# adaLN block with SSM and FP4 feed-forward on one core: where VectorE's scan products, scans and splits stand among the chunks, and the later places of the last tiles' transposes

### Which function is being tuned?

```python
mod = (_silu(c) @ wmod).reshape(4, 6, 1, -1)             # sa, ca, ga, sb, cb, gb
h = _layernorm(x) * (1 + ca) + sa
# first half: gate, scan along time, and a term with the mean over time
g = sigmoid(einsum('btd,ed->bte', h, gate_w) + gate_b);  u_g = h * g
d_eff = d + mean_t(u_g) @ d_lr_u @ d_lr_v / 4            # rank 4
s = G * cumsum(b * u_g / G_safe, axis=1)                 # G = cumprod(tanh(a)) along time
x = x + ga * (c * s + d_eff * u_g)
# second half: a gated feed-forward with FP4 weights, 512 -> 2 x 1408 -> 512
h = _layernorm(x) * (1 + cb) + sb
gate_up = einsum('bsh,oh->bso', h, dequant(gate_up_packed, gate_up_scales))
y = einsum('bsi,hi->bsh', silu(gate) * up, dequant(down_packed, down_scales))
x = x + gb * y / sqrt(mean(y * y) + 1e-6)
```

### Which lines change?

In tiles with a gate (n up to 11) the four `scan_tail` calls, which stood two at the end of chunk 2 and two at the end of chunk 3, stand one at the end of chunk 1, one at the end of chunk 2, one ahead of the last `add_parts` of chunk 3 and one behind it. Where a sequence ends (j of 3) they stand, one ahead of each of the last two `add_parts` of chunk 3, and two at its end. `scan_mul` on ScalarE moves to match, `gated(m, 3)` goes behind `add_parts(q, 3)` of chunk 2, and `split_h(m, 3)` goes ahead of `split_x(n, 2)` in chunk 0. In the last four tiles the scans stand in chunks 0, 1, 3 and 4, the products in 3, 4 and 5, and `y_T`, the statistics, the norm and the first transposes for the feed-forward come one to two chunks later.

```diff
@@ ScalarE, step @@
+                late = not with_a
...
-                    if with_p and i in (7, 8):
-                        h_evac(r, 2 * i - 14, apb)
+                    if with_p and i in ((9, 10) if late else (7, 8)):
+                        h_evac(r, 2 * i - (17 if late else 14), apb)
...
-                        if i in (2, 3):
-                            scan_mul(r, 2 * i - 4)
-                            scan_mul(r, 2 * i - 3)
-                        if i in (5, 6):
-                            norm_p(r, 2 * i - 10)
-                            norm_p(r, 2 * i - 9)
-                        if i in (7, 8):
-                            h_evac(r, 2 * i - 13, apb)
+                        if with_a and n % TPB < TPB - 1 and i in (1, 2):
+                            scan_mul(r, 2 * i - 2)
+                            scan_mul(r, 2 * i - 1)
+                        if with_a and n % TPB == TPB - 1 and i == 3:
+                            scan_mul(r, 0)
+                            scan_mul(r, 1)
+                            scan_mul(r, 2)
+                            scan_mul(r, 3)
+                        if not with_a and i in (1, 2, 4, 5):
+                            scan_mul(r, {1: 0, 2: 1, 4: 2, 5: 3}[i])
+                        if i in ((7, 8) if late else (5, 6)):
+                            norm_p(r, 2 * i - (14 if late else 10))
+                            norm_p(r, 2 * i - (13 if late else 9))
+                        if i in ((8, 9) if late else (7, 8)):
+                            h_evac(r, 2 * i - (16 if late else 13), apb)
@@ VectorE, step @@
-                    if i == 0 and n:
-                        split_x(n, 2)
                     if n and with_a and i == 0:
                         split_h(m, 3)
                     if i == 0 and n:
+                        split_x(n, 2)
+                    if i == 0 and n and with_a:
                         split_x(n, 3)
-                    if with_p and i == 1:
+                    if with_p and i == 1 and not late:
                         scan(r, 2)
                         scan(r, 3)
...
-                    if with_p and i in (4, 5):
-                        add_x(r, 2 * i - 8, apb)
+                    if with_p and i in ((6, 7) if late else (4, 5)):
+                        add_x(r, 2 * i - (12 if late else 8), apb)
                     add_parts(q, 1)
...
+                    if n and i == 0 and late:
+                        split_x(n, 3)
...
+                    if with_p and with_a and i == 3 and j == TPB - 1:
+                        scan_tail(r, 0)
                     add_parts(q, 2)
...
+                    if with_p and with_a and i == 3:
+                        scan_tail(r, 1 if j == TPB - 1 else 2)
                     add_parts(q, 3)
+                    if with_a and i == 2 and j < TPB - 1:
+                        gated(m, 3, j)
...
-                    if with_p:
-                        if i == 2:
+                    if with_p and not late:
+                        if i == 1:
                             keep_carry(r, 3)
-                            scan_tail(r, 0)
-                            scan_tail(r, 1)
-                        if i == 3:
+                        if i in (1, 2) and j < TPB - 1:
+                            scan_tail(r, i - 1)
+                        if i == 3 and j < TPB - 1:
+                            scan_tail(r, 3)
+                        if i == 3 and j == TPB - 1:
                             scan_tail(r, 2)
                             scan_tail(r, 3)
+                    if with_p and late:
+                        if i in (0, 1, 3, 4):
+                            e = {0: 0, 1: 1, 3: 2, 4: 3}[i]
+                            scan(r, e)
+                            keep_carry(r, e)
+                        if i in (3, 4):
+                            scan_tail(r, i - 3)
+                        if i == 5:
+                            scan_tail(r, 2)
+                            scan_tail(r, 3)
@@ TensorE, step @@
-                    if with_p and i in (4, 5):
-                        y_T(bk, r, 2 * i - 8)
-                    if with_p and i in (7, 8):
-                        h_T(bk, r, 2 * i - 14)
+                    if with_p and i in ((6, 7) if late else (4, 5)):
+                        y_T(bk, r, 2 * i - (12 if late else 8))
+                    if with_p and i in ((9, 10) if late else (7, 8)):
+                        h_T(bk, r, 2 * i - (17 if late else 14))
...
-                    if with_p and i in (7, 8):
-                        h_T(bk, r, 2 * i - 13)
+                    if with_p and i in ((8, 9) if late else (7, 8)):
+                        h_T(bk, r, 2 * i - (16 if late else 13))
```

More of the change, by code:

```diff
@@ L589, in step @@
                     if n + 1 < NT:
-                        if i == 4:
+                        if i == (4 if n + TPB < NT else 6):
                             rstd_p(n + 1, 0, 2)
-                        if i == 5:
+                        if i == (5 if n + TPB < NT else 7):
                             rstd_p(n + 1, 2, 4)
@@ L1122, in step @@
                         gated(m, 1, j)
-                    if with_a and i == 2:
+                    if with_a and i == 2 and j == TPB - 1:
                         gated(m, 3, j)
-                        if j == TPB - 1:
-                            u_total(m)
+                        u_total(m)
                     if n and i == 2:
                         final(n - 1, 2)
-                    if with_p and i in (4, 5):
-                        add_x(r, 2 * i - 8, apb)
+                    if with_p and i in ((6, 7) if late else (4, 5)):
+                        add_x(r, 2 * i - (12 if late else 8), apb)
                     add_parts(q, 1)
-                    if with_p and i in (4, 5):
-                        stats_p(r, 2 * i - 8)
+                    if with_p and i in ((6, 7) if late else (4, 5)):
+                        stats_p(r, 2 * i - (12 if late else 8))
+                    if n and i == 0 and late:
+                        split_x(n, 3)
                     if with_p and i == NCH - 1:
                         split_x(r, 0)
+                    if with_p and with_a and i == 3 and j == TPB - 1:
+                        scan_tail(r, 0)
                     add_parts(q, 2)
@@ L1141, in step @@
                         final(n - 1, 3)
-                    if with_p and i == 0:
+                    if with_p and i == 0 and not late:
                         scan(r, 0)
                         scan(r, 1)
-                    if with_p and i == 1:
+                    if with_p and i == 1 and not late:
                         keep_carry(r, 0)
@@ L1148, in step @@
                         keep_carry(r, 2)
-                    if with_p and i in (4, 5):
-                        add_x(r, 2 * i - 7, apb)
+                    if with_p and i in ((6, 7) if late else (4, 5)):
+                        add_x(r, 2 * i - (11 if late else 7), apb)
                     if with_a and i in (0, 1):
@@ L1154, in step @@
                         split_x(r, 1)
+                    if with_p and with_a and i == 3:
+                        scan_tail(r, 1 if j == TPB - 1 else 2)
                     add_parts(q, 3)
+                    if with_a and i == 2 and j < TPB - 1:
+                        gated(m, 3, j)
                     if with_a and i == 2 and j == TPB - 1:
                         new_coef(bt + 1, apb)
-                    if with_p:
-                        if i == 2:
+                    if with_p and not late:
+                        if i == 1:
                             keep_carry(r, 3)
-                            scan_tail(r, 0)
-                            scan_tail(r, 1)
-                        if i == 3:
+                        if i in (1, 2) and j < TPB - 1:
[3 more added lines that the diff above has]
+                        if i == 3 and j == TPB - 1:
                             scan_tail(r, 2)
                             scan_tail(r, 3)
[L1166 to L1169, removed]
+                    if with_p and late:
[8 more added lines that the diff above has]
+                            scan_tail(r, 3)
+                    if with_p:
+                        if i in ((6, 7) if late else (4, 5)):
+                            s0 = 2 * i - (12 if late else 8)
+                            stats_p(r, s0 + 1)
+                            aggr_p(r, s0)
+                            aggr_p(r, s0 + 1)
                     if with_next:
@@ L1402, in step @@
                         low_rank(bk, bt + 1)
-                    if with_p and i in (4, 5):
-                        y_T(bk, r, 2 * i - 7)
-                    if with_p and i in (7, 8):
-                        h_T(bk, r, 2 * i - 13)
+                    if with_p and i in ((6, 7) if late else (4, 5)):
+                        y_T(bk, r, 2 * i - (11 if late else 7))
+                    if with_p and i in ((8, 9) if late else (7, 8)):
```

(1 more changed line is left out.)

### What did one profiled run look like?

The page is one execution under the profiler, slowest core; times in us unless marked ns, Lnnn a source line. Parts: engine busy times, 40 slices in busy tenths (PEclk is TensorE's granted clock), DMA queues, the critical chain, the costliest instruction groups (busy, mean ns, idle before and its releaser), DMA issues.

```text
span 1616.4 us, 21991 instructions
## 1 busy us (share of the span) xinstructions
PE 1488.5 (92%) x6674; PEld 1153.1 (71%) x6674; DVE 1266.7 (78%) x1998; ACT 858.6 (53%) x1452; POOL 720.5 (45%) x795
## 2 busy tenths in 40 slices
PE   6786399999999999999999999999999989898997
PEld 2343278777777878777777878777777777777785
DVE  2336477988888797988888797989888797979764
ACT  3462636555564746555564746555564454555543
POOL 3102334453635454453634454453535354545454
PEclk9998599999999999999999999999999999999999
DMA  7414120222323040322313040322312121212010
GB/s 197 137 59 147 53 78 27 87 96 72 112 59 117 20 149 21 105 86 72 111 59 121 18 149 21 112 78 72 112 59 99 41 90 40 98 33 100 25 53 26
DMA packets 79263, 129.85 MB, mean 80 GB/s; under 512 B 15773, under 2 KB 17693, under 8 KB 79145
## 3 DMA queue, kind: packets, MB, share of 16 engines
q1 hardware_dynamic: 79144, 128.45, 24.6%
HBM read 78.08 MB, written 50.34 MB: 79 GB/s over the span
## 4 chain that ended last, share of the span: by engine, by line
PE 65%; DVE 10%; issue 10%; ACT 2%; POOL 0%; DVEq 0%; POOLq 0%; ACTq 0%
PE y_ps L1280 8%; PE y_ps L1282 8%; PE y_ps L1281 8%; PE bank L1267 5%; PE up_ps L1267 5%; PE gate_ps L1267 5%; PE bank L1268 5%; PE up_ps L1268 5%; PE gate_ps L1268 5%; PE bank L1215 3%; DVE gate_sum L1001 3%; DVE chan_p L952 3%; PE bank L1220 2%; PE bank L1238 2%; DVE up_sum L1001 2%
## 5 line engine op out<-in xcount | busy, mean ns | idle before, releaser
L540 POOL TENSOR_TENSOR up_sum<-up_sum,gate_sum 128x512 f32<-128x512 f32 x176 | 264.5, 1503 | 357.3 <-ACT gate_sum L712 357.0
L547 POOL TENSOR_TENSOR h<-up_sum,h 128x512 fp32r<-128x512 f32 x176 | 230.1, 1307 | 143.0 <-ACT h L718 143.0
L1280 PE MATMUL y_ps<-dn_w,h 128*128 128x512 f32 x704 | 276.2, 392 | 2.6 <-POOL h L547 1.2
L1282 PE MATMUL y_ps<-dn_w,h 128*128 128x512 f32 x704 | 275.5, 391 | 0.0
L1281 PE MATMUL y_ps<-dn_w,h 128*128 128x512 f32 x704 | 275.1, 391 | 0.0
L712 ACT ACTIVATE gate_sum<-gate_sum 128x512 f32<-128x512 f32 x176 | 110.8, 630 | 277.0 <-DVE gate_sum L1001 276.2
L1267 PE MATMUL gate_ps<-ffn_x,gu_w 128*128 128x512 f32 x470 | 191.8, 408 | 7.2 <-DVE gate_sum L1001 4.8
L1267 PE MATMUL up_ps<-ffn_x,gu_w 128*128 128x512 f32 x469 | 190.9, 407 | 7.5 <-DVE gate_sum L1001 5.5
L1267 PE MATMUL bank<-ffn_x,gu_w 128*128 128x512 f32 x469 | 191.3, 408 | 6.6 <-DVE gate_sum L1001 4.4
L1001 DVE SCALAR_TENSOR_TENSOR gate_sum<-bank,gu_scale,gate_sum 128x512 f32<-128x512 f32 x176 | 131.2, 745 | 72.9 <-PE bank L1268 72.6
L718 ACT ACTIVATE h<-up_sum 128x512 fp32r<-128x512 f32 x176 | 111.1, 631 | 138.0 <-POOL up_sum L540 137.8
(11 more groups left out here) (135 smaller groups left out, 2764.5 us busy)
## 6 DMA issues: line engine op xcount, KB each, us to landing
rows<-in_L_attn_u_dram SPq DMA_DIRECT2D x64, 256.0 KB, 3.9
ug_scratch<-ugo SPq DMA_DIRECT2D x64, 256.0 KB, 2.4
chan_p<-ug_scratch SPq DMA_DIRECT2D x64, 256.0 KB, 3.2
xb<-in_L_attn_u_dram SPq DMA_DIRECT2D x64, 256.0 KB, 3.7
xnew_scratch<-xb SPq DMA_DIRECT2D x64, 256.0 KB, 2.0
xb<-xnew_scratch SPq DMA_DIRECT2D x32, 256.0 KB, 4.6
fin<-xnew_scratch SPq DMA_DIRECT2D x32, 256.0 KB, 4.9
out_dram<-xb SPq DMA_DIRECT2D x32, 256.0 KB, 2.0
```

Of the source, the lines that this page charges most:

```text
L540: nc.gpsimd.tensor_tensor(Tu[:, q % 2, :], Tu[:, q % 2, :], Tg[:, q % 2, :], ALU.mult).then_inc(S_["h_ok"], 1)
L547: nc.gpsimd.tensor_tensor(H2[:, q % 2, :], Tu[:, q % 2, :], H1[:, q % 2, :].bitcast(F32), ALU.subtract).then_inc(S_["h2_ok"], 1)
L1280: nc.tensor.matmul(yps[s][:, :], H1[:, q % 2, rows_], V1[:, i, :], start=(i == 0), stop=False)
L1282: nc.tensor.matmul(yps[s][:, :], H2[:, q % 2, rows_], V1[:, i, :], start=False, stop=(i == NCH - 1)).then_inc(S_["d_mm"], 1)
```

### How fast was the old version?

| | |
|---|---|
| median of three runs | 1625.05 us |
| the profiled execution's own time | 1619.29 us |
| its span in the trace | 1616.4 us |
| TensorE busy | 1488.5 us (92% of the span) |
| VectorE busy | 1266.7 us (78%) |
| ScalarE busy | 858.6 us (53%) |
| GpSimd busy | 720.5 us (45%) |
| TensorE's share of the chain that ended last | 65% |
| VectorE's share of it | 10% |
| `add_parts`, one product of it (L1001), mean | 741 to 746 ns |

### What did the forecast say?

TensorE bounds the kernel, and only its idle time can be won. Terms of 10 + 1 + 12 = 23 us, less about 4 for new short waits, gave a likeliest time of 1606 us, range 1600 to 1614.

### What happened to the run time?

Faster: a run takes 0.67% less time than it did.

The changed kernel takes 1612.17 us (median of four runs, 1611.09 to 1615.65) where the kernel before takes 1625.22 us (four runs, 1624.34 to 1626.07). The ratio is 0.9933, with a 95% interval from 0.9920 to 0.9945: faster, by 13 us in the medians and by 11 us by the ratio. The forecast was 19 us.

The account below looks back on a forecast made before the run.

Parts of the forecast that it names:

- The products of the scan, 10 us: In nine tiles with a gate, the first transpose back loses nearly all its wait: 9 x 1.1 = 10 us.
- The strongest rival: Product ahead of PSUM emptying stalls 1.2 us in twelve tiles, late norms delay transposes: about 1631 us (chance of slower 0.03).
- The ends of sequences, nothing or up to 1 us lost in each: In the three tiles where a sequence ends, all four products stay in chunk 3: nothing, or up to 1 us lost each.
- The order of the splits, 1 us: Splits put in order let the gate start without its wait of 2.4 us in ten places; counted as 1 us.
- The last tiles, 12 us won: Last tiles: scans spread from chunks 0 and 1, transposes later, idle from 5.2 to 1 us: 3 tiles x 4 = 12 us.
- 4 us for such waits: Taken off the whole sum for new short waits: norms against the later transposes, ScalarE's products in chunk 3; about 4 us.

### Why was the prediction partly right and partly wrong?

The main cause of the faster time is in the tiles that have a gate, in two small moves of VectorE's work. With the scan's products put back to pairs there, the kernel took 1624.02 us; with the two splits at a tile's start put back in their old order, 1622.23 us; the changed kernel takes 1612.17 us and the kernel before 1625.22 us. So each is worth 10 to 12 us when it is taken out alone. The new places in the last four tiles cost 4 to 6 us of that: put into the kernel before by themselves they gave 1628.90 us against 1623.65, and without them the changed kernel took 1606.47 us. From the kernel with the last tiles' part alone to the changed one, both moves, with the one at the ends of sequences, are worth 16 to 17 us together, less than the two taken out one by one add up to; the lengths in the traces give 10 and 8.6 us.

- **What bounds the kernel.** The prediction said that only TensorE's idle time can be won. Right for what was won: each gain is a stall of TensorE that goes. Of what was lost, the falls of the clock are another kind, in which TensorE is busy and slower.
- **The products of the scan, 10 us.** The prediction expected the first transpose back to lose its wait in nine tiles, because one product fewer stands behind the last emptying of chunk 3. Right in place and size: chunk 4 fell from 8.71 to 7.59 us in each of them, 10.1 us, TensorE's wait for that product fell from 18.4 us in 14 places to 8.6 in 6, and setting it back cost 11.9 us. The strongest rival, that a product ahead of the emptying of a PSUM bank stalls TensorE by 1.2 us, didn't come: chunk 3 takes 6.52 us for 6.44 (0.5 us over the nine tiles).
- **The ends of sequences, nothing or up to 1 us lost in each.** Right as far as the times can show: with these tiles set back the kernel took 1613.19 us, no difference from 1612.17 that the runs can tell. The stall of 1.5 us in chunk 3 moved into chunk 4, as one of 1.07. Together the two chunks take 17.3 us before and 17.0 after, but where the clock fell, 18.3 and 19.8 us: more than the 1 us that was allowed, from a fall that the prediction didn't have.
- **The order of the splits, 1 us.** The prediction had TensorE's wait for the gate's split go, and it went; but that is not what was won, and the term was mis-sized by a factor of almost ten: 8.6 us by the lengths of chunks 0 and 1 in eleven tiles, 10.1 us by the run that set the order back. The price came from the list of waits (2.4 us), which shows 0.24 us at a place where the starts of the matmuls lose 0.5, and nothing of the 0.25 us a tile that is lost behind it. The cause was inside VectorE's instructions: with the old order each of VectorE's two splits for the feed-forward took 1.78 us at this place (in tile 5), with the new one 0.68, and the five splits in a row 5.3 and 3.1 us. The difference each time is one of GpSimd's products, 1.3 us alone, that runs inside VectorE's instruction. The page's totals had a trace of it, as VectorE's busy time fell by 21 us with no instruction removed and GpSimd's rose by 28. The Trainium skill, page "SBUF — State Buffer", section "SBUF: two separate sides", says of the port pair that VectorE and GpSimd share: "The shared pair is an **exclusive lock**, not a bandwidth split", and that the one that starts first has it for the whole instruction while the other waits. The trace agrees: 1.78 us is 0.68 and most of a 1.3 us product. Two tiles of the kernel with the scan's products set back show that this makes the time, and not the wait for the gate's split: they had the new order and no such wait, but the product got in there too, TensorE stood at the next PSUM bank instead, and chunk 0 took 12.77 us for 12.12. Why the new order nearly always keeps the product out isn't shown.
- **The last tiles, 12 us won.** Wrong in sign: 4 to 6 us lost. The step that failed is the one from "VectorE has too much work in chunks 0 and 1" to "spread it and 1 us of idle is left". The relief came (chunk 1 fell from 9.6 to 6.4 us), but the prediction didn't follow what waits at the new places. Of the 5.2 us of idle that it counted there, 1.2 were in chunk 4, the first transpose back waiting for two products in a row, which the spreading doesn't touch. Two products still stand in a row at the end of the chunk ahead of the first transpose back, so its 1.2 us stayed; chunk 2 got 0.9 us longer as VectorE waits there for GpSimd's row scale; and a transpose in the middle of chunk 8 had to wait for two norms of ScalarE that take 2.25 us and had not been priced: 2.2 us a tile. The sum had 4 us for such waits in the whole kernel. Nor is that transpose the one fault: with it and its fellows a place later, chunk 8 fell from 9.0 to 6.4 us, chunk 10 grew from 7.5 to 9.9, and the kernel took 1610.72 us, no difference that can be shown. At both places that were tried, these transposes meet a wait of about the same cost.
- **The clock.** The prediction took the granted clock as given. In the profiled execution of the changed kernel it fell to half at four places, in or just behind the second of two stalls of TensorE. A fall of 3.4 us lengthened its stretch by 1.2 to 1.6 us and the one of 6.8 us by 2.8, about 7 us in all. Two of the four are part of the last tiles' loss (84.4 and 84.3 us with a fall, 82.8 without), two are at ends of sequences.

The forecast of 19 us for a measured 11 to 13 was so near only because two errors of opposite sign met: beside the 10 us that held, 1 us was 9 to 10, won by another mechanism than the one named, and 12 us were a loss of 4 to 6. That nearness is luck.

### What carries over to other kernels?

Before work is moved to a later place, list for the new place what it waits for and what waits for it, with the length of each from the trace; a stage with too much work is only half of the sum. Where VectorE and GpSimd both work on SBUF, compare the shortest, median and longest time of one instruction (0.68, 1.37 and 1.78 us for VectorE's split in the kernel before): where they differ, the other engine may be inside it, and another order may be worth more than the waits listed. Price a wait from the starts of the matmuls around it and not from the list alone: here 0.24 us listed were 0.5. Where executions of one kernel scatter, compare lengths of tiles within the traces: here equal tiles agree within 0.1 us while the start of the first one moves by 6 us.

### What did the runs show of the hardware that was not expected?

The granted clock can fall after stalls that are short. In chunk 4 of tile 3 of the changed kernel TensorE stood 1.07 us, worked for 1.4 us and stood 1.65 us, and the clock was at half (1.2 GHz) in the stretch from 510 to 514 us. The kernel before has a stall of 1.53 and one of 1.66 us in the same tile, but 7.7 us from start to start, and its clock stayed at full speed. The same pair of stalls doesn't always do it. Counted over the traces:

| place | executions of the place | falls |
|---|---|---|
| chunk 4 at a sequence's end, stalls close together (five kernels) | 15 | 8 |
| the same, stalls a chunk apart (three kernels) | 9 | 0 |
| chunk 8 or 9 of tiles 12 to 14, with the transpose in the middle of chunk 8 (five kernels) | 15 | 8 |
| chunk 10 of the same tiles, with these transposes a place later (one kernel) | 3 | 1 |
| the same tiles as in the kernel before (two kernels) | 6 | 0 |

Chunk 4 takes 10.51 us without a fall, 11.76 to 12.12 with one of 3.4 us and 13.29 with one of 6.8 us. That is part of why executions of these kernels scatter by several microseconds; what decides a single case stays open.

VectorE's instructions in a row held GpSimd off for long: one of its products, 1.3 us alone, took 4.02 us beside five VectorE instructions, the length of their rest and its own. With the old order of the same five it took 2.21 us, or 1.61 where it got in one instruction sooner. The 4.02 us cost nothing that the length of the chunk shows.
